# Moving ten steps of a hand-placed schedule in a two-block attention kernel

### Which function is being tuned?

```python
# block one
h1 = _ln(x, n1_g, n1_b)
x = _attn(h1, h1, q1, k1, v1, o1_w, o1_b, 20) + x
h2 = _ln(x, n2_g, n2_b)
x = _attn(h2, context, q2, k2, v2, o2_w, o2_b, 20) + x
h3 = _ln(x, n3_g, n3_b)
a, g = jnp.split(h3 @ ff_w1 + ff_b1, 2, axis=-1)
x = a * gelu(g) @ ff_w2 + ff_b2 + x
# block two: hidden_states = residual = x, 8 heads of 20
enc, ca = context[:, :508, :], context[:, 508:, :]
hs = _mha(hidden_states @ Wq, enc @ Wk, enc @ Wv)
ca_q1 = jnp.einsum('btc,th->bch', ca, Wq_ca)[:, indices, :]
ca_hs1 = _mha(ca_q1, residual, residual)
ca_hs2 = _mha(ca_hs1 @ Wq, ca @ Wk_ca, ca @ Wv_ca)
out = (hs + ca_hs2) @ Wout + b_out + residual
```

### Which lines change?

Ten numbers of the table `AT` change. No instruction is added or removed. The numbers are slots after the end of a turn, save `rows_cam`, which is counted back from the start of the cam turn. `qt` and `xT` are the last projection of a sequence in block one and the transposition ahead of it; `fin` is the projection with Wout; `cam2_5` is a VectorE reduction of the small attention; `out` and `q` follow self-attention, `lnT2`, `ffg` and `ffa` cross-attention.

```diff
-    "out": 9.2,
+    "out": 8.7,
     "lnT1": 15.5,
-    "q": 19.8,
+    "q": 19.6,
     "outTc": 6.5,
     "outc": 8.7,
-    "lnT2": 15,
-    "ffg": 17,
+    "lnT2": 15.5,
+    "ffg": 17.5,
     "ffg_by": 2.4,
-    "ffa": 25.4,
+    "ffa": 24.9,
...
-    "xT": 40.3,
-    "qt": 44.5,
-    "rows_cam": 34.5,
+    "xT": 40,
+    "qt": 42.5,
+    "rows_cam": 36,
...
-    "cam2_5": 26.3,
+    "cam2_5": 25.3,
     "hsumT": 8.3,
-    "fin": 11.7,
+    "fin": 13.7,
```

### Where does the old version spend its time?

The page is one execution under the profiler, slowest core; times in us unless marked ns, Lnnn a source line. Parts: engine busy times, 40 slices in busy tenths (PEclk is TensorE's granted clock), DMA queues, the critical chain, the costliest instruction groups (busy, mean ns, idle before and its releaser), DMA issues.

```text
span 863.3 us, 24125 instructions
## 1 busy us (share of the span) xinstructions
PE 770.4 (89%) x9848; PEld 393.1 (46%) x9848; DVE 586.4 (68%) x1225; ACT 525.8 (61%) x1068; POOL 261.7 (30%) x292
## 2 busy tenths in 40 slices
PE   4679899979988888999999999989899998999996
PEld 2234444434433433444444444445445565555554
DVE  7465767658777667676767676776537657777782
ACT  3225666656556657767666676766775655566654
POOL 5543556544344211112112212131414221111111
PEclk8667999999999879999999999999999999999999
DMA  5463333433334021111111112100224334444410
GB/s 126 114 165 92 103 109 94 125 96 83 109 103 124 23 73 19 34 40 49 47 48 43 53 36 60 36 25 18 73 69 117 91 94 120 121 125 128 132 33 16
DMA packets 65765, 68.37 MB, mean 79 GB/s; under 512 B 16084, under 2 KB 59736, under 8 KB 63928
## 3 DMA queue, kind: packets, MB, share of 16 engines
q1 hardware_dynamic: 65128, 66.53, 28.1%
q10 hardware_dynamic: 528, 0.31, 0.1%
HBM read 46.61 MB, written 19.78 MB: 77 GB/s over the span
## 4 chain that ended last, share of the span: by engine, by line
PE 68%; DVE 18%; ACT 6%; issue 5%; DMA 1%; POOL 1%; SPq 1%; POOLq 0%; DVEq 0%; ACTq 0%
PE misc L799 26%; PE o_bank L1031 14%; PE mx_bank L977 12%; PE st_bank L1006 9%; DVE neg_max L1267 9%; ACT probs L1188 3%; DVE rest L1243 2%; PE misc L805 1%; PE misc L1042 1%; PE misc L955 1%; PE misc L956 1%; ACT hT L1083 1%; DVE x_sb L1249 1%; PE misc L989 1%; DVE ctx_sb L1329 1%
## 5 line engine op out<-in xcount | busy, mean ns | idle before, releaser
L1267 DVE TENSOR_REDUCE neg_max<-mx_bank 128x1 f32<-128x512 f32 (+3 forms) x640 | 412.2, 682 | 177.6 <-PE mx_bank L977 176.5
L1188 ACT ACTIVATE probs<-st_bank 128x512 f32<-128x512 f32 (+1 forms) x672 | 357.1, 570 | 181.3 <-PE st_bank L1006 179.6
L977 PE MATMUL mx_bank<-k_rows,q_rows 48*128 48x256 bf16 (+2 forms) x768 | 183.8, 352 | 33.0 <-DVE neg_max L1267 24.7
L1031 PE MATMUL o_bank<-probs,v_rows 128*32 128x256 f32 (+2 forms) x2688 | 178.1, 381 | 1.1 <-ACT probs L1188 1.0
L1006 PE MATMUL st_bank<-q_rows,k_rows 50*128 50x256 bf16 (+1 forms) x1216 | 150.3, 278 | 10.6 <-ACT probs L1188 9.5
L977 PEld LDWEIGHTS mx_bank<-k_rows,q_rows 48*128 48x128 bf16 (+1 forms) x768 | 49.9, 96 | 128.7 <-DVE neg_max L1267 91.1
L1006 PEld LDWEIGHTS st_bank<-q_rows,k_rows 50*128 50x128 bf16 (+1 forms) x1216 | 58.4, 98 | 101.1 <-issue 51.0
L1031 PEld LDWEIGHTS o_bank<-probs,v_rows 128*32 128x32 f32 (+1 forms) x2688 | 75.3, 112 | 63.1 <-issue 30.8
L799 PE MATMUL misc<-hT,w_ff 128*32 128x256 f32 x1280 | 79.0, 387 | 3.2 <-ACT hT L1083 3.2
L1399 POOL TENSOR_TENSOR ff_buf<-ff_buf 128x1280 f32<-128x1280 f32 x8 | 23.2, 2900 | 122.3 <-DVE ff_buf L1258 122.3
L799 PEld LDWEIGHTS misc<-hT,w_ff 128*32 128x32 f32 x1280 | 40.2, 111 | 31.5 <-issue 5.3
(11 more groups left out here) (129 smaller groups left out, 917.6 us busy)
## 6 DMA issues: line engine op xcount, KB each, us to landing
ctx_scr<-ff_buf SPq DMA_DIRECT2D x16, 384.0 KB, 3.6
k_rows<-ctx_scr SPq DMA_DIRECT2D x16, 240.0 KB
k_rows<-ctx_scr SPq DMA_DIRECT2D x24, 160.0 KB
kc_rows<-xT_scr SPq DMA_DIRECT2D x48, 80.0 KB
k_rows<-ctx_scr SPq DMA_DIRECT2D x8, 480.0 KB
qk_parts<-cakv_scr SPq DMA_DIRECT2D x8, 480.0 KB, 4.2
qk_scr<-qk_parts SPq DMA_DIRECT2D x16, 192.0 KB, 3.1
k_rows<-ctx_scr SPq DMA_DIRECT2D x8, 320.0 KB
```

Source lines behind the costliest of these rows:

```text
L977: last = nc.tensor.matmul(mx_bank[no % MX_BANKS][0:n_q, r * f.nk:(r + 1) * f.nk], q_of(f, b)[row:row + f.rows, slot, q0:q0 + n_q], k_of(f, ...
L1031: last = nc.tensor.matmul(o_bank[HW * k:HW * (k + 1), half_of * f.nq:(half_of + 1) * f.nq], v_tile(f, b, kt, ks, GH * g + k), probs[0:ks, ...
L1188: nc.scalar.activation(probs[:, u % P_RING, k, 0:2 * f.nq], bank[:, 0:2 * f.nq], ACT.Exp, scale=f.scale).then_inc(exp_done, 1)
L1267: nc.vector.tensor_reduce(neg_max[c % 2][0:f.n_q, col:col + f.per_bank], mx_bank[no % MX_BANKS][0:f.n_q, 0:f.per_bank * f.nk].rearrange("p ...
```

### What were the times without the change?

| | |
|---|---|
| median of 3 | 864.9 us |
| profiled execution | 865.1 us, span 863.3 us |
| TensorE busy | 770.4 us (89%) |
| VectorE busy | 586.4 us (68%) |
| ScalarE busy | 525.8 us (61%) |
| GpSimd busy | 261.7 us (30%) |
| mean granted TensorE clock | 0.954 |

### What was predicted before the run?

TensorE, busy 89% of the span, was taken as the bound, so only waits could change. 864.9 minus 3 to 5 us, partly discounted for score matmuls delayed up to 1.9 us, gave 862.3 us, range 857.5 to 868.

### Did it help?

The edit cost 1.5% of the run time.

The changed kernel took 875.2 us (median; 872.88 to 886.06), the kernel before 864.64 us (862.74 to 865.1): ratio 1.0152, 95% interval 1.0104 to 1.0201. It is slower by 1.5%: clear of noise, though under 2%. The forecast was 862.3 us. The ratio comes from the fast executions alone, 18 of the 21 of the changed kernel, whose median is 878.5 us, and not from the four behind the 875.2 us, one of which (886.06) was slow, so it is larger than the quotient of the two medians (1.0122).

What follows compares the result with a forecast made beforehand.

Steps and rivals of the forecast that it cites:

- All moves of half a slot or less: Norm, feed-forward and output moves: shift existing waits of 0.2 to 0.5 us a little; about nothing, plus or minus 2 us.
- The earlier last projection of a sequence: Third attention's q projection, two slots earlier, fills TensorE's 0.61 us wait: saves 0.4 to 0.6 us per block, 3 to 5 together.
- The last stage: Eight turns of 23 us: small attention's reduction one slot earlier, final projection two slots later; counted as 0.
- nothing was to change after the last attention: End of the kernel: the final chain depends on data alone, so no change.
- The way to the other side: Earlier projection's copy and subtraction precede awaited work; final projection hits next block's transposes: 868.5 us; chance of slower 0.33.

### Why was the prediction wrong?

The kernel went from 864.64 to 875.2 us (ratio 1.0152, 1.0104 to 1.0201) where 862.3 us was forecast, with a range up to 868. Turns are counted from 0, one for each sequence, from one ScalarE copy of the attention output to the next. The main cause is two exchanges of neighbours that half a slot brought about, in places that repeat from turn to turn: without them, and with the feed-forward put back, the changed kernel took 859.16 us, against 860.96 for the kernel before on that chip. By an estimate from the turns at full clock, all moves together account for some 8 to 10 us of about 13; the rest is likely half-clock time, which wasn't separated.

- **All moves of half a slot or less were put at about nothing, plus or minus 2 us.** This step failed, and the whole loss is in it. With `out` alone moved by 0.5 the kernel took 870.01 us against 860.96 (ratio 1.011, 1.0047 to 1.0172); with `lnT2` alone moved by 0.5 it took 868.67 us against 859.13 (ratio 1.011, 1.0077 to 1.0144). With both put back, and the feed-forward with them, the changed kernel took 859.16 us against 860.96 (ratio 0.9967, 0.9935 to 0.9998). A slot number acts only through the order that it gives, so a move's size says nothing; who its neighbours are does.
- **What `out` does.** The residual addition after self-attention comes ahead of a subtraction on VectorE and waits 1.55 us there for TensorE. The subtraction would free the PSUM bank that TensorE needs to transpose the maxima; TensorE's wait for it grew from 0.36 to 1.22 us, and self turn 2 from 28.27 to 29.14 us. Moving the addition on VectorE's list alone, with TensorE's list untouched, gives 29.15 us there and the ratio 1.0122 (1.007 to 1.0173). Turns 1 to 3 lose 0.87 to 0.92 us; turns 5 and 7, where the addition has other neighbours, lost 0.46 and 0.57 us.
- **What `lnT2` does.** After cross-attention, a transposition of 0.63 us that covered a wait of TensorE for a VectorE maximum comes behind it: waits of 0.56 and 0.21 us open, the ScalarE copy and the gate projection behind it come later, and with this move alone the cross turn grows from 46.31 to 47.46 us. The moved feed-forward brings that to 47.24 us, and the earlier `qt` to 47.04 us in the changed kernel. The feed-forward's move also makes the first text turn 0.84 us longer.
- **The earlier last projection of a sequence, `qt`, was to save 0.4 to 0.6 us per block, 3 to 5 us together.** The mechanism was right for the cross turns and the size was off: the wait of 0.61 us ahead of it went away, a new one of 0.21 us came, and cross turns 2 to 6 fell from 46.31 to 46.11 us, 0.2 us each. In the first cam turn the projection used to cover a wait that now stands open (1.21 us; the turn went from 8.15 to 9.46 us), and the second text turn gained 1.16 us. The saving of 3 to 5 us isn't there. With this move alone the kernel took 863.07 us against 860.96, ratio 1.0019 (0.9981 to 1.0058), no difference that can be seen.
- **The last stage was counted as zero, and nothing was to change after the last attention.** The sum is near zero, by offsetting parts. At full clock five pairs of cam and text turns went from 23.05 to 22.90 us or nearly so, and the second text turn from 24.32 to 22.12 us; the first cam turn lost 1.3 us, the first text turn 0.8 us and the last one 0.45 us. Behind the last attention the kernel took 12.24 us instead of 9.22, but with 11.2 us of it at half clock; with the six other numbers moved alone it took 9.22 us.
- **The way to the other side** that was named, copies and subtractions of the earlier projection in front of work that TensorE waits for, at 868.5 us (0.5 us in each of eight blocks on top of 864.9 would be 868.9), isn't what happened. The kind of harm was right, one list's order holding up another engine's bank; the place was wrong.
- **The clock, which was left out.** The lost time at full clock can be estimated from the turns: 0.92 + 0.87 + 0.87 + 0.46 + 0.57 = 3.7 us in self turns 1, 2, 3, 5 and 7; 0.94 us in cross turn 1 (as measured with `lnT2` and the feed-forward alone moved) and 5 × 0.73 us in cross turns 2 to 6, 4.6 us together; and about -0.3 us in the last stage. That is 8 us, or up to 10 us if self turns 4 and 6, whose half-clock slices differ from kernel to kernel, lost 0.87 us each as well. The ratio is worth about 13 us. Each half-clock slice of 3.4 us made a cross turn 1.4 to 1.5 us longer, and there were three in cross turns 1 to 6 after and none before. With the addition moved on VectorE's list alone the same turns give 3.7 to 5.4 us, while the interval of its ratio begins at 6.0 us, so there too the turns at full clock don't account for all of the time. How much of the measured ratio is clock isn't shown: in the profiled executions self turns 4 to 7 with cross turn 0 took 160.29 us before and 167.44 us after, with 27.3 and 41.0 us at half clock.

### What carries over to other kernels?

Before moving a step in an in-order list by any amount, look up which neighbours it passes on each engine. It is harmful to pass a step that frees a buffer the critical engine needs next if the moved step's own input comes later, and to take a filler out of a wait that it covers; in a stage that repeats, 0.7 to 1.2 us was paid each time here. Put such neighbours side by side from the trace first; the size of the number in the table tells nothing.

### What did the runs show of the hardware?

Half-clock slices came with the short waits that were added. The kernel after, in cross turn 3, by stretches (us from the start, length, busy us of each engine with instructions, granted clock, DMA share, GB/s):

```profile
442.00:447.00 5.00, 3.91 (x36) 1.58 (x35) 4.00 (x8) 2.59 (x6) 2.58 (x3) 1.00 0.45 138
447.00:450.40 3.40, 2.94 (x28) 1.59 (x32) 1.12 (x2) 1.28 (x3) 0.00 (x0) 0.51 0.06 18
```

The columns of engines are TensorE's matmuls and weight loads, VectorE, ScalarE and GpSimd.

TensorE was busy 3.91 of 5 us and its longest idle time there was 0.56 us; then the clock fell to the lower level for 3.4 us, and the gate projection, 1.93 us in cross turn 4, took 3.38:

```profile
446.42 0.47 PE L977 MATMUL mx_bank<-k_rows,q_rows 48*128 48x512 bf16 x2
447.46 3.38 PE L799 MATMUL misc<-hT,w_ff 128*32 128x256 f32 x32 [0.57 <-ACT hT L1083]
```

The same stretch one turn later, in cross turn 4, has the same waits and nearly the same busy times, and no slice followed it:

```profile
490.50:495.50 5.00, 3.90 (x36) 1.58 (x35) 4.00 (x8) 2.59 (x6) 2.58 (x3) 1.00 0.44 128
```

The kernel with `lnT2` alone moved, in cross turn 5:

```profile
529.50:534.50 5.00, 3.65 (x34) 1.40 (x33) 3.88 (x7) 2.58 (x6) 2.62 (x3) 1.00 0.54 142
534.50:537.90 3.40, 2.90 (x28) 1.59 (x32) 0.00 (x0) 1.32 (x3) 0.00 (x0) 0.51 0.28 86
```

In the profiled executions of the three kernels with `lnT2` at 15.5, 7 of the 18 cross turns 1 to 6 have such a slice in this place, 14.0 to 16.2 us into the turn; of the 30 in the five kernels with it at 15, none has. Cross turn 7 has no such exchange, and there the kernel before has a slice too. That these waits help to bring the drop is therefore likely but not shown, and why one turn has it and the next not stays open. The Trainium skill, in "TensorE: Matmul & The Clock Gate", section "A second HAM failure mode: psum-queue depth-cycling", tells of a kernel whose matmul groups had very short idle times between them and whose clock went to and fro between its two levels; the rows above agree with that in the seven turns with a slice, and cross turn 4 shows that such waits don't always bring it.

The clock also spreads the times. The kernel before took 855.96 to 866.89 us in 25 runs on one chip, and up to the end of the first self-attention turn the profiled executions had 23.9 to 47.8 us at half clock, with no order by the change. Turns at the same clock agreed to some 0.02 us across chips, so effects of 0.2 us were read from single turns that no median could show.
